# Loading the attention operand stacks in 12 grouped transfers with interleaved rows instead of 24 single ones

## The chip, the cores and the metric

One core of one Trainium2 chip runs the whole program in one launch. The metric is the device time of an execution in microseconds. Engines are called as in the profile: PE (TensorE), DVE (VectorE), ACT (ScalarE), POOL (GpSimd) and SP (SyncE); SP only issues transfers here.

## The reference

A small language model on 8 sequences of 512 tokens with 128 features: a convolution tower, one layer of differential attention, and a mixture of 64 experts with 6 chosen per token. The change lies in attention, whose core is, for 8 heads of 16 features and two maps:

```python
q1 = heads(x @ Q1_w.T);  k1 = heads(x @ K1_w.T + K1_b)
q2 = heads(x @ Q2_w.T);  k2 = heads(x @ K2_w.T + K2_b)
a1 = softmax(einsum('bhqd,bhkd->bhqk', q1, k1) / 4)
a2 = softmax(einsum('bhqd,bhkd->bhqk', q2, k2) / 4)
o  = einsum('bhqk,bhkd->bhqd', a1 - lam * a2, v)
```

Everything is float32 in the reference.

## The kernel before, in words

The program has three phases behind one another, with barriers between them: the tower (until about 440 us), attention together with the router (until about 1102 us), and the experts.

**Scores in parts.** In attention PE computes the scores in bfloat16. Each of the four projections of a batch (j = 0: Q1, 1: K1, 2: Q2, 3: K2) is split into three bfloat16 parts, high, middle and low, which together hold the float32 value. ACT writes the high part (split, L917), POOL or DVE takes the rest (take_rest, L1035, L1174), ACT writes the middle part (middle, L922), and POOL the low one (low, L1039). They lie in `parts[:, j % 2, part, :]`. A score is then the sum of six products: high x high, high x middle, middle x high, middle x middle, high x low, low x high. To get it from one matmul, the operands are stacked: 6 x 16 = 96 rows (partitions) of a stack hold, for each term, the 16 features of one part; the Q stack's term k is part `Q_PART[k]` and the K stack's is `K_PART[k]`. The first map's stacks take the partitions 0 to 95; the second map's take 64 to 111 for terms 0 to 2 and 16 to 63 for terms 3 to 5 (term_row). Two further rows of a Q stack hold the maxima of the scores, split in two, and two rows of ones in the K stack subtract them. The matmul at L786 uses all rows; the one at L771 uses only the 48 rows of the first three terms, for the maxima.

**The way through DRAM.** The features of a projection lie as (feature of head, head) on 128 partitions, so a row of a stack, one feature of all 8 heads with 512 tokens each, is 8 KB in one piece only in DRAM. SP stores the three parts of a projection in one transfer of 384 KB (keep_parts, L632) and, once it has landed, loads the stack with one transfer for each term, 16 partitions of 8 KB (load_stack, L641). There are two sets of four stacks, one for each parity of the batch, and 8 batches.

**Order of the work.** A step is (t, g): batch t, group g of four groups of 16 units. In step (t, g) PE runs, unit by unit, the 16 maxima matmuls of group g of batch t (stage M), the 16 score matmuls of two groups earlier (stage X, at L786), the products with V, and at fixed units the projections of batch t + 1 (F) and the tail of batch t - 1 (T, R). DVE reduces each maxima matmul (L1224), ACT takes the exponential of each score tile (L954). After a group's maxima PE transposes them at its fourth unit (L799), DVE splits them (L1194, L1189), and SP stores them (L671) and loads them into the rows of the Q stacks (L674). SP's order is written out by hand: in each step first the maxima rows of the group before; then in g = 1 the stores of j = 0 and 1 of the next batch; in g = 2 the store of j = 2, the loads of j = 0, 1 and 2, the store of j = 3 and the loads of j = 3. SP stands still while it waits for the landing of a store. PE waits for all four stacks of a batch at the first unit of (t, 0), which is called a hand-over below; in the first batch it waits for j = 0, 1 at unit 0 and for j = 2, 3 at unit 8. All transfers of SP go through one queue onto the same 16 DMA engines; POOL issues the scatter of the routed rows (L1081) by its own queue.

Of the kernel before, what the change touches and what calls it, by code (L numbers as in the profile page):

```python
# [10 lines left out]
ALU = mybir.AluOpType  # L11
ACT = mybir.ActivationFunctionType
# [3 lines left out]
B, S, D = 8, 512, 128  # L16
# [406 lines left out]
HEADS, HD = 8, 16  # L423
# [1 line left out]
GROUPS = 4  # L425
UNITS = 16
TERMS = 6
Q_PART = (0, 0, 1, 1, 0, 2)
K_PART = (0, 1, 0, 1, 2, 0)
KT = TERMS * HD  # L430
KM = KT + 2
NR = 11
# [2 lines left out]
MAX_TERMS = 3  # L435
# [1 line left out]
K_ROWS = (KM, 64 + MAX_TERMS * HD)  # L437


def term_row(m, k):  # L440

    return k * HD if m == 0 else (64 + k * HD if k < MAX_TERMS else (k - MAX_TERMS + 1) * HD)


def attention_constants(nc, ctx):
# [29 lines left out]
def attention(nc, io, X, H2, Z2, picks, picked, dram, consts, consts_in, passed, over):  # L475
# [7 lines left out]
    with ExitStack() as ctx:  # L483
# [23 lines left out]
        q32 = sb("q32", [P, S])  # L507
        rest = sb("rest", [P, S])
        parts = sb("parts", [P, 2, 3, S], BF16)
        stack = [[sb(f"stack{p}{j}", [P, HEADS, S], BF16) for j in range(4)] for p in range(2)]  # L510
# [49 lines left out]
        psB, psC = bank("psB"), bank("psC")  # L560
# [28 lines left out]
        loaded = [sem(f"loaded{j}") for j in range(4)]  # L589

        sp_passed, pool_passed, act_passed, dve_passed = passed
# [34 lines left out]
        @block.sync  # L626
        def _(sp):
            def keep_parts(b, j):
                sp.wait_ge(parts_ready, 4 * b + j + 1).then_inc(sp_passed, 1)
                if not (isinstance(b, int) and b == 0):  # L630
                    sp.wait_ge(loaded[j], 16 * TERMS * b).then_inc(sp_passed, 1)
                sp.dma_start(dram["parts"][j].rearrange("a p t -> p a t"), parts[:, j % 2]).then_inc(stored[j], 16)  # L632

            def load_stack(b, j, par):
                sp.wait_ge(stored[j], 16 * b + 16).then_inc(sp_passed, 1)
                if not (isinstance(b, int) and b < 2):

                    sp.wait_ge(smm_done, 4 * UNITS * (b - 1)).then_inc(sp_passed, 1)
                for k in range(TERMS):
                    part = (Q_PART, K_PART)[j % 2][k]  # L640
                    sp.dma_start(stack[par][j][term_row(j // 2, k):term_row(j // 2, k) + HD],  # L641
                                 dram["parts"][j, part].rearrange("(d h) t -> d h t", h=HEADS)
                                 ).then_inc(loaded[j], 16)


            def first():
                keep_parts(0, 0)
                keep_parts(0, 1)
                load_stack(0, 0, 0)
                keep_parts(0, 2)  # L650
                load_stack(0, 1, 0)
                keep_parts(0, 3)
                sp.wait_ge(stack_cleared, 4).then_inc(sp_passed, 1)
                load_stack(0, 2, 0)
                load_stack(0, 3, 0)
                sp.wait_ge(consts_ready, 2).then_inc(sp_passed, 1)
                for p in range(2):
                    for j in (1, 3):
                        sp.dma_start(stack[p][j][MAXIMA_AT[j // 2]:MAXIMA_AT[j // 2] + 2].rearrange("a h (n c) -> a (h n) c", c=P),
                                     ones[0:KM - KT, :].unsqueeze(1).to_broadcast([KM - KT, HEADS * QT, P])  # L660
                                     ).then_inc(ones_rows, 16)

            def step(t, g, par):
                if has(t, g, "Mprev"):

                    n, b, gg, flip = at(t, g, 1)
                    p = par ^ flip
                    sp.wait_ge(rows_ready, n + 1).then_inc(sp_passed, 1)
                    if not (isinstance(n, int) and n == 0):
                        sp.wait_ge(rows_loaded, 32 * n).then_inc(sp_passed, 1)  # L670
                    sp.dma_start(dram["rows"].rearrange("a u t -> u a t"), mp[:]).then_inc(rows_stored, 16)  # L671
                    sp.wait_ge(rows_stored, 16 * n + 16).then_inc(sp_passed, 1)
                    for m in range(MAPS):
                        sp.dma_start(stack[p][2 * m][MAXIMA_AT[m]:MAXIMA_AT[m] + 2, 2 * gg:2 * gg + 2, :],  # L674
                                     dram["rows"][:, 8 * m:8 * m + 8, :].rearrange("a (h q) t -> a h (q t)", h=2)
                                     ).then_inc(rows_loaded, 16)
                if has(t, g, "F"):
                    if g == 1:
                        keep_parts(t + 1, 0)
                        keep_parts(t + 1, 1)  # L680
                    if g == 2:
                        keep_parts(t + 1, 2)
                        load_stack(t + 1, 0, 1 - par)
                        load_stack(t + 1, 1, 1 - par)
                        load_stack(t + 1, 2, 1 - par)
                        keep_parts(t + 1, 3)
                        load_stack(t + 1, 3, 1 - par)

            run(sp, step, first)

        @block.tensor
        def _(pe):
# [39 lines left out]
            def step(t, g, par):  # L732
# [17 lines left out]
                for u in range(UNITS):  # L750
                    if has(t, g, "M"):
                        if (t, g) == (0, 0):
                            if u % 8 == 0:
                                for j in (0, 1) if u == 0 else (2, 3):
                                    pe.wait_ge(loaded[j], 16 * TERMS * (t + 1))
                            slots = (u,)
                        else:
                            if g == 0 and u == 0:
                                for j in range(4):
                                    pe.wait_ge(loaded[j], 16 * TERMS * (t + 1))  # L760
                            slots = (u, u + 1) if u % 2 == 0 else ()
                        if slots:
                            m = 4 * UNITS * t + UNITS * g + slots[-1]
                            if m >= 3:
                                pe.wait_ge(max_ready, m - 2)
                        for s in slots:
                            m = 4 * UNITS * t + UNITS * g + s
                            mp_, i = scores_at(t, g, s)
                            h, q = 2 * g + i // 4, i % 4
                            r = 64 * mp_  # L770
                            pe.matmul(ps_m[m % 3][:], stack[par][2 * mp_][r:r + MAX_TERMS * HD, h, q * P:(q + 1) * P],  # L771
                                      stack[par][2 * mp_ + 1][r:r + MAX_TERMS * HD, h, :], start=True, stop=True
                                      ).then_inc(mxmm_done, 1)
# [110 lines left out]
        def _(act):  # L884
# [21 lines left out]
            def split(b, j):  # L906

                n = 4 * b + j
                act.wait_ge(proj_done, n + 1)
                if not (isinstance(n, int) and n == 0):  # L910
                    act.wait_ge(rest_ready, n)
                if not (isinstance(n, int) and n < 2):
                    act.wait_ge(stored[j ^ 2], (16 * b if j < 2 else 16 * b + 16))
                bias = {"bias": kbias[:, j:j + 1]} if j % 2 else {}
                f = ACT.Identity if j % 2 else ACT.Copy
                act.activation(q32[:], psC[:], f, **bias)
                act.activation(parts[:, j % 2, 0, :], psC[:], f, **bias).then_inc(hi_ready, 1)  # L917

            def middle(b, j):
                n = 4 * b + j  # L920
                act.wait_ge(rest_ready, n + 1)
                act.activation(parts[:, j % 2, 1, :], rest[:], ACT.Copy).then_inc(mid_ready, 1)  # L922

            def values(b, par):
                act.wait_ge(v_done, b + 1)
# [75 lines left out]
        def _(pool):  # L1001
# [29 lines left out]
            def take_rest(b, j):  # L1031

                pool.wait_ge(hi_ready, 4 * b + j + 1).then_inc(pool_passed, 1)
                pool.wait_ge(parts_ready, 4 * b + j).then_inc(pool_passed, 1)
                pool.tensor_tensor(rest[:], q32[:], parts[:, j % 2, 0, :], ALU.subtract).then_inc(rest_ready, 1)  # L1035

            def low(b, j):
                pool.wait_ge(mid_ready, 4 * b + j + 1).then_inc(pool_passed, 1)
                pool.tensor_tensor(parts[:, j % 2, 2, :], rest[:], parts[:, j % 2, 1, :], ALU.subtract  # L1039
                                   ).then_inc(parts_ready, 1)  # L1040

            def first():
# [96 lines left out]
        def _(dve):  # L1139
# [29 lines left out]
            def take_rest(b, j):  # L1169
                n = 4 * b + j  # L1170
                dve.wait_ge(hi_ready, n + 1)
                if not (isinstance(n, int) and n == 0):
                    dve.wait_ge(parts_ready, n)
                dve.tensor_tensor(rest[:], q32[:], parts[:, j % 2, 0, :], ALU.subtract).then_inc(rest_ready, 1)  # L1174

            def first():
                for part in range(3):
# [731 lines left out]
```

## Time and profile before

| | |
|---|---|
| median of 3 runs | 1518.56 us (1518.21 to 1522.41) |
| the profiled execution | 1516.85 us |
| its span | 1514.8 us |
| mean granted clock of PE | 0.933 |
| busy: PE, DVE, ACT, POOL | 1326.2, 1005.4, 702.4, 534.7 us |
| DMA moved in all | 168.80 MB |
| maxima matmuls L771 | 512, 110.7 us busy |
| score matmuls L786 | 512, 200.3 us busy |
| stack loads L641 | 192 issues of 128 KB |

The profile is of one execution. A wait is put down to what ended it; "issue" is time in which an engine waited for nothing that the profile shows. Times on the timeline are from the span's start. The DMA share is the mean busy share of the core's 16 DMA engines, where a busy engine may be moving much or little, so it is read together with the GB/s.

### The profile page before, as it was taken

Reading aid. Unit: us, or ns where it says so; the run is one execution under the profiler, and the core shown is the slowest. Engines: PE = TensorE matmul, PEld = TensorE weight load, DVE = VectorE, ACT = ScalarE, POOL = GpSimd, SP = SyncE. Lnnn points to the kernel's source line nnn. Section 1 sums busy time; section 2 is a strip of 40 time slices with the busy share of each in tenths; the row PEclk is TensorE's granted clock in tenths of the full one; section 3 lists DMA queues with packets and bytes.
Section 4 is the critical chain, followed back from the end, with each engine's and each line's share of the span. In section 5 each row is a group of like instructions: output and inputs, shape, how many; then the busy total and the mean of one; then the engine's idle time right before and its main releaser. Section 6 shows DMA issues by size and latency. Waiting matters only on the chain. (4 is left out here: it accounts for less than half of the span.)

```text
span 1514.8 us, 26460 instructions
## 1 busy us (share of the span) xinstructions
PE 1326.2 (88%) x8628; PEld 800.1 (53%) x8628; DVE 1005.4 (66%) x2235; ACT 702.4 (46%) x1330; POOL 534.7 (35%) x607
## 2 busy tenths in 40 slices
PE   6999999999965879787787979798489999999995
PEld 5999999999951223222222323222246665544442
DVE  6566666666563658777786868685347775577775
ACT  3433343334422558676675757576244444322221
POOL 2221122111212212366666666646100000277774
PEclk9999999999975789998999989899689999999998
DMA  7950000000006425171707070700078888567798
GB/s 219 405 217 1 0 0 0 0 0 0 1 1 127 84 44 106 33 136 34 147 32 129 28 125 28 120 8 10 0 260 288 285 282 282 188 186 185 188 183 95
DMA packets 99820, 168.80 MB, mean 111 GB/s; under 512 B 20143, under 2 KB 61494, under 8 KB 96534
## 3 DMA queue, kind: packets, MB, share of 16 engines
q1 hardware_dynamic: 90518, 152.18, 35.7%
q0 software_dynamic: 9216, 15.58, 6.8%
q8 instruction: 41, 0.67, 0.2%
q14 instruction: 45, 0.37, 0.1%
HBM read 95.97 MB, written 74.97 MB: 113 GB/s over the span
## 5 line engine op out<-in xcount | busy, mean ns | idle before, releaser
L1224 DVE TENSOR_REDUCE nm<-ps_m 128x1 f32<-128x512 f32 x512 | 336.2, 680 | 118.9 <-PE ps_m L771 116.7
L954 ACT ACTIVATE ex<-ps_e 128x512 f32<-128x512 f32 x512 | 295.7, 599 | 170.8 <-PE ps_e L786 163.7
L1823 POOL DMA_INDIRECT got<-expert_out,idx x144 | 141.4, 982 | 260.2 <-DMA expert_out<-yt 216.7
L786 PE MATMUL ps_e<-stack 98*128 98x512 bf16 (+1 forms) x512 | 200.3, 402 | 21.1 <-ACT ex L954 11.2
L209 PE MATMUL y<-conv_w,X 128*128 (+1 forms) x1536 | 183.3, 277 | 0.0
L771 PE MATMUL ps_m<-stack 48*128 48x512 bf16 x512 | 110.7, 415 | 81.8 <-DMA stack<-parts_scratch 64.7
L209 PE MATMUL y<-conv_w,hidden 128*128 (+1 forms) x1536 | 182.0, 275 | 0.0
L209 PEld LDWEIGHTS y<-conv_w,X 128*128 128x128 f32 x1536 | 178.0, 193 | 0.0
L209 PEld LDWEIGHTS y<-conv_w,hidden 128*128 128x128 f32 x1536 | 176.6, 192 | 0.0
L161 POOL TENSOR_TENSOR X<-X,gb 128x512 f32<-128x512 f32 x64 | 66.5, 1039 | 305.9 <-PE y L209 305.9
L1081 POOL DMA_INDIRECT dispatched<-R,sidx x144 | 142.7, 991 | 63.8 <-issue 48.8
L368 DVE TENSOR_REDUCE sumsq<-sq 128x4 f32<-128x512 f32 x128 | 87.7, 685 | 98.1 <-ACT sq L268 98.1
L786 PEld LDWEIGHTS ps_e<-stack 98*128 98x128 bf16 (+1 forms) x512 | 48.2, 98 | 197.2 <-ACT ex L954 124.6
L746 PE MATMUL ps_o<-ex,Vx 128*32 128x512 f32 x1024 | 143.3, 632 | 2.7 <-ACT ex L954 0.7
L268 ACT ACTIVATE sq<-y 128x512 f32<-128x512 f32 x128 | 76.5, 598 | 143.3 <-PE y L209 143.3
L771 PEld LDWEIGHTS ps_m<-stack 48*128 48x128 bf16 x512 | 25.7, 94 | 174.9 <-issue 97.4
L1682 ACT ACTIVATE act_g<-pg 128x512 f32<-128x512 f32 x66 | 39.4, 597 | 132.5 <-PE pg L1600 129.6
L380 DVE TENSOR_TENSOR z_tower<-y,rstd 128x512 f32<-128x512 f32 x128 | 88.5, 691 | 7.4 <-DVE rstd L374 0.3
L169 PE MATMUL t<-ident_t,z_tower 128*128 128x128 f32 x544 | 81.5, 273 | 4.1 <-DVE z_tower L362 2.3
L273 ACT ACTIVATE std<-sumsq,eps_tower 128x4 f32<-128x4 f32 x128 | 38.1, 297 | 99.0 <-DVE sumsq L368 99.0
L1702 DVE TENSOR_TENSOR hid<-pu,act_g 128x384 f32<-128x384 f32 x64 | 35.6, 556 | 70.1 <-ACT act_g L1656 70.0
L1650 ACT ACTIVATE xT<-px 128x384 f32<-128x384 f32 x128 | 56.1, 488 | 55.9 <-PE px L1560 55.7
(214 smaller groups left out, 1976.1 us busy)
## 6 DMA issues: line engine op xcount, KB each, us to landing
dispatched<-zrow SPq DMA_DIRECT2D x48, 512.0 KB, 5.5
stack<-parts_scratch SPq DMA_DIRECT2D x192, 128.0 KB, 4.7
rows<-dispatched SPq DMA_DIRECT2D x32, 768.0 KB, 5.2
expert_out<-yt SPq DMA_DIRECT2D x32, 768.0 KB, 3.8
gates_spread<-dense_gates SPq DMA_DIRECT2D x128, 128.0 KB, 3.6
parts_scratch<-parts SPq DMA_DIRECT2D x32, 384.0 KB, 2.7
wgu<-in_experts_gu SPq DMA_DIRECT2D x64, 128.0 KB, 2.0
wdn<-in_experts_down SPq DMA_DIRECT2D x64, 64.0 KB, 1.8
```

Source lines behind the costliest of these rows:

```text
L169: last = pe_.transpose(dst[:, q * P:(q + 1) * P], src[:, q, :], ident[:])
L209: last = pe_.matmul(ps_y[c % RING][:, q, :], src[:, s, q * P + t:q * P + t + P], W[:, layer, n, t, :], start=(t == 0), stop=(t == TAPS - 1))
L268: act.activation(sq[:, c % 2, :], ps_y[c % RING][:].rearrange("p q d -> p (q d)"), ACT.Square).then_inc(sq_ready, 1)
L368: dve.tensor_reduce(sumsq[:, c % RING, :], sq[:, c % 2, :].rearrange("p (q d) -> p q d", q=QT), AX.X, ALU.add).then_inc(sumsq_ready, 1)
L380: dve.tensor_tensor(z[:, c % RING], ps_y[c % RING][:], rstd[:, c % RING, :].unsqueeze(2).to_broadcast([P, QT, D]), ALU.mult).then_inc(z_re ...
L746: last = pe.matmul(ps_o[32 * j:32 * j + 32, :], Vx[p][:, c, 2 * gg + j % 2, :], ex[:, 4 * (c % 2) + j, :], start=(c == 0), stop=(c == QT - 1))
L771: pe.matmul(ps_m[m % 3][:], stack[par][2 * mp_][r:r + MAX_TERMS * HD, h, q * P:(q + 1) * P], stack[par][2 * mp_ + 1][r:r + MAX_TERMS * HD, ...
L786: pe.matmul(ps_e[u % 2][:], stack[p][2 * m_ + 1][0:K_ROWS[m_], h, c * P:(c + 1) * P], stack[p][2 * m_][0:K_ROWS[m_], h, :], start=True, st ...
L954: act.activation(ex[:, 4 * (c % 2) + u % 4, :], ps_e[u % 2][:], ACT.Exp, scale=float(HD) ** -0.5).then_inc(exp_done, 1)
L1081: pool.indirect_dma_start(dram["rows_x"], bass.IndirectOffsetOnAxis(ap=sidx[:, q, k:k + 1], axis=0), R[par][:, q, :], None, bounds_check=E ...
L1224: dve.tensor_reduce(nm[:, g % 2, col:col + 1], ps_m[m % 3][:], AX.X, ALU.max, negate=True).then_inc(max_ready, 1)
L1823: pool.indirect_dma_start(got[m % NG][:, k, :], None, dram["rows_y"], bass.IndirectOffsetOnAxis(ap=idx[:, m, k:k + 1], axis=0)).then_inc(g ...
```

## The change

The three parts of a projection are laid down in another order for K than for Q (`PLACE`: high, middle, low for Q; low, middle, high for K). A stack is then loaded in three transfers in place of six (`STACK_LOADS`: first term, first part or None, count). For Q: the high part twice by a broadcast source over 32 partitions, the middle part over 16, and all three parts over 48. For K: middle and high over 32, high over 16, and low, middle, high over 48. Within a transfer the rows are interleaved: partition `count * feature + i` holds part i of that feature, in the same way in both stacks, so that the same six products are summed. The bytes written are the same: 96 partitions x 8 KB for each stack.

```diff
-Q_PART = (0, 0, 1, 1, 0, 2)
-K_PART = (0, 1, 0, 1, 2, 0)
+PLACE = ((0, 1, 2), (2, 1, 0))
+STACK_LOADS = (((0, None, 2), (2, 1, 1), (3, 0, 3)), ((0, 1, 2), (2, 2, 1), (3, 0, 3)))
...
-def term_row(m, k):
-
-    return k * HD if m == 0 else (64 + k * HD if k < MAX_TERMS else (k - MAX_TERMS + 1) * HD)
+def term_rows(m, k, count):
+
+    first = k * HD if m == 0 else (64 + k * HD if k < MAX_TERMS else (k - MAX_TERMS + 1) * HD)
+    return slice(first, first + count * HD)
...
-                    sp.wait_ge(loaded[j], 16 * TERMS * b).then_inc(sp_passed, 1)
+                    sp.wait_ge(loaded[j], 16 * len(STACK_LOADS[j % 2]) * b).then_inc(sp_passed, 1)
...
-                for k in range(TERMS):
-                    part = (Q_PART, K_PART)[j % 2][k]
-                    sp.dma_start(stack[par][j][term_row(j // 2, k):term_row(j // 2, k) + HD],
-                                 dram["parts"][j, part].rearrange("(d h) t -> d h t", h=HEADS)
-                                 ).then_inc(loaded[j], 16)
+                image = dram["parts"][j].rearrange("a (d h) t -> d a (h t)", h=HEADS)
+                for k, part, count in STACK_LOADS[j % 2]:
+                    if part is None:
+                        src = image[:, 0:1].to_broadcast([HD, count, HEADS * S])
+                    else:
+                        src = image[:, part:part + count]
+                    sp.dma_start(stack[par][j][term_rows(j // 2, k, count)].rearrange("p h t -> p (h t)"), src).then_inc(loaded[j], 16)
```

The other changed lines put `len(STACK_LOADS[j % 2])` (3) for `TERMS` (6) in PE's waits, and `PLACE[j % 2][0]`, `[1]`, `[2]` for the slots 0, 1, 2 of the high, middle and low part in split, middle, take_rest and low.

## Rows read from the trace of the kernel before

**Rows 1.** Page, part 2: DMA busy tenths and GB/s in 40 slices
```profile
DMA  7950000000006425171707070700078888567798
GB/s 219 405 217 1 0 0 0 0 0 0 1 1 127 84 44 106 33 136 34 147 32 129 28 125 28 120 8 10 0 260 288 285 282 282 188 186 185 188 183 95
```

**Rows 2.** Chain that ended last, first piece: start us, us, what
```profile
1102.34 3.90 DMA wdn<-in_experts_down
```

**Rows 3.** Waits of PE: us in total, times, longest us
```profile
PE ps_m L771 <- DMA stack<-parts_scratch: 64.7, 9, 8.6
PE ps_m L771 <- DVE nm L1224: 15.2, 43, 0.8
...
PE ps_e L786 <- DMA stack<-maxima_scratch: 8.0, 7, 1.4
```

**Rows 4.** Timeline of PE: start us, us, what [idle before <-releaser]
```profile
477.25 1.98 PE L771 MATMUL ps_m<-stack 48*128 48x512 bf16 x4 [8.21 <-DMA stack<-parts_scratch]
...
486.37 4.36 PE L771 MATMUL ps_m<-stack 48*128 48x512 bf16 x8 [4.17 <-DMA stack<-parts_scratch]
...
544.86 0.61 PE L771 MATMUL ps_m<-stack 48*128 48x512 bf16 x2 [8.55 <-DMA stack<-parts_scratch]
546.50 1.03 PE L786 MATMUL ps_e<-stack 98*128 98x512 bf16 x2 [1.03 <-DMA stack<-maxima_scratch]
...
613.73 0.61 PE L771 MATMUL ps_m<-stack 48*128 48x512 bf16 x2 [5.77 <-DMA stack<-parts_scratch]
615.48 1.03 PE L786 MATMUL ps_e<-stack 98*128 98x512 bf16 x2 [1.14 <-DMA stack<-maxima_scratch]
```

**Rows 5.** Timeline of SP, loads and stores of one hand-over
```profile
585.25 10.03 SPq L641 DMA_DIRECT2D stack<-parts_scratch  x18
595.47 0.38 SPq L632 DMA_DIRECT2D parts_scratch<-parts  x1
605.80 2.62 SPq L641 DMA_DIRECT2D stack<-parts_scratch  x6
608.60 0.32 SPq L671 DMA_DIRECT2D maxima_scratch<-mp  x1
613.75 0.53 SPq L674 DMA_DIRECT2D stack<-maxima_scratch  x2
```

**Rows 6.** Windows: busy us (x) per engine, granted clock, DMA share, GB/s; tower last
```profile
588.00:604.00 16.00, 15.29 (x89) 4.57 (x83) 14.47 (x36) 11.17 (x20) 1.69 (x3) 1.00 1.01 144
...
614.00:620.00 6.00, 4.86 (x18) 0.86 (x17) 3.62 (x12) 2.10 (x4) 1.34 (x3) 0.52 0.01 3
...
60.00:70.00 10.00, 10.00 (x92) 10.00 (x91) 7.09 (x14) 5.30 (x10) 1.04 (x1) 1.00 1.02 406
```

**Rows 7.** Timeline of POOL: its last operation on the parts of j = 3
```profile
587.71 1.16 POOL L1039 TENSOR_TENSOR parts<-rest,parts 128x512 bf16<-128x512 f32 x1 [1.48 <-ACT parts L922]
```

**Rows 8.** Page, part 6: DMA issues, KB each, median us to landing
```profile
stack<-parts_scratch SPq DMA_DIRECT2D x192, 128.0 KB, 4.7
...
parts_scratch<-parts SPq DMA_DIRECT2D x32, 384.0 KB, 2.7
wgu<-in_experts_gu SPq DMA_DIRECT2D x64, 128.0 KB, 2.0
```

**Rows 9.** Timeline of PE: transposes of the maxima, fourth unit of a group
```profile
526.33 0.28 PE L799 MATMUL psB<-ident,nm 128*16 128x128 f32 x1
...
550.81 0.42 PE L799 MATMUL psB<-ident,nm 128*16 128x128 f32 x1
...
596.39 0.27 PE L799 MATMUL psB<-ident,nm 128*16 128x128 f32 x1
...
619.79 0.29 PE L799 MATMUL psB<-ident,nm 128*16 128x128 f32 x1
...
1028.57 0.27 PE L799 MATMUL psB<-ident,nm 128*16 128x128 f32 x1
...
1043.49 0.27 PE L799 MATMUL psB<-ident,nm 128*16 128x128 f32 x1
```

More of the change, by code:

```diff
@@ L754, in step @@
                                 for j in (0, 1) if u == 0 else (2, 3):
-                                    pe.wait_ge(loaded[j], 16 * TERMS * (t + 1))
+                                    pe.wait_ge(loaded[j], 16 * len(STACK_LOADS[j % 2]) * (t + 1))
                             slots = (u,)
@@ L759, in step @@
                                 for j in range(4):
-                                    pe.wait_ge(loaded[j], 16 * TERMS * (t + 1))
+                                    pe.wait_ge(loaded[j], 16 * len(STACK_LOADS[j % 2]) * (t + 1))
                             slots = (u, u + 1) if u % 2 == 0 else ()
@@ L916, in split @@
                 act.activation(q32[:], psC[:], f, **bias)
-                act.activation(parts[:, j % 2, 0, :], psC[:], f, **bias).then_inc(hi_ready, 1)
+                act.activation(parts[:, j % 2, PLACE[j % 2][0], :], psC[:], f, **bias).then_inc(hi_ready, 1)
             def middle(b, j):
@@ L921, in middle @@
                 act.wait_ge(rest_ready, n + 1)
-                act.activation(parts[:, j % 2, 1, :], rest[:], ACT.Copy).then_inc(mid_ready, 1)
+                act.activation(parts[:, j % 2, PLACE[j % 2][1], :], rest[:], ACT.Copy).then_inc(mid_ready, 1)
             def values(b, par):
@@ L1034, in take_rest @@
                 pool.wait_ge(parts_ready, 4 * b + j).then_inc(pool_passed, 1)
-                pool.tensor_tensor(rest[:], q32[:], parts[:, j % 2, 0, :], ALU.subtract).then_inc(rest_ready, 1)
+                pool.tensor_tensor(rest[:], q32[:], parts[:, j % 2, PLACE[j % 2][0], :], ALU.subtract).then_inc(rest_ready, 1)
             def low(b, j):
                 pool.wait_ge(mid_ready, 4 * b + j + 1).then_inc(pool_passed, 1)
-                pool.tensor_tensor(parts[:, j % 2, 2, :], rest[:], parts[:, j % 2, 1, :], ALU.subtract
+                pool.tensor_tensor(parts[:, j % 2, PLACE[j % 2][2], :], rest[:], parts[:, j % 2, PLACE[j % 2][1], :], ALU.subtract
                                    ).then_inc(parts_ready, 1)
@@ L1173, in take_rest @@
                     dve.wait_ge(parts_ready, n)
-                dve.tensor_tensor(rest[:], q32[:], parts[:, j % 2, 0, :], ALU.subtract).then_inc(rest_ready, 1)
+                dve.tensor_tensor(rest[:], q32[:], parts[:, j % 2, PLACE[j % 2][0], :], ALU.subtract).then_inc(rest_ready, 1)
             def first():
```

## The prediction

> **What bounds the kernel now.** I read the page first, then the chain, PE's waits, PE's and SP's timelines, and last the windows. The page's slices show the stretch that the change touches, the attention phase: slices 13 to 28, where the DMA engines are busy at 7 tenths in every second slice and move only 106 to 147 GB/s; before and behind it the same engines move 405 and 288 GB/s at 9 and 8 tenths [rows 1]. The chain of work that ended last begins at 1102.34 us [rows 2], where the expert phase starts behind a barrier. It says nothing of attention, but whatever moves the end of attention moves the end of the kernel by as much, since nothing of the expert phase's start overlaps it. So the question is what PE waits for in attention. By far the largest wait is "stack<-parts_scratch", 64.7 us in 9 times; VectorE's maxima are at 15.2 and the loads of the maxima rows at 8.0 [rows 3].
>
> The timeline of PE shows where the nine lie: two in the first batch (8.21 and 4.17 us), and one at each of the seven hand-overs from one batch to the next, where PE reads the next batch's stacks for the first time [rows 4]. The longest of the seven is 8.55 us and the shortest 5.77; together they are 64.7 - 8.21 - 4.17 = 52.3 us. Right behind each stands a second wait of about 1.1 us, for the maxima rows (8.0 us for seven). In between PE is dense: 15.29 of 16 us busy, while VectorE has 14.47 [rows 6]. So attention is bound by PE with VectorE close behind, and at each hand-over by the transfers.
>
> Why are the transfers late? In SP's timeline of one hand-over [rows 5] the three stacks j = 0, 1, 2 are 18 transfers, issued from 585.25 on. The store of the parts of j = 3 is issued at 595.47, and its last operand had been finished by POOL at 587.71 + 1.16 = 588.87 [rows 7]. That store lands only at 605.80, when the six loads of j = 3 can be issued, and PE starts at 613.73, 7.9 us later. In all this time the 16 DMA engines are busy without a gap, a share of 1.01, but at 144 GB/s [rows 6]. The j = 3 store simply stands behind 18 slow transfers. 128 KB at 144 GB/s is 0.91 us. The other way round: from the first issue to the store's landing pass 20.55 us, less 2.7 for the store alone (its median landing [rows 8]) and 1 for the way of the first load leaves 16.9 for 18. I use **0.94 us for one transfer of 16 partitions**.
>
> Are they slow for their bytes or their shape? In the tower the same engines, as busy (1.02), store 406 GB/s out of 128 partitions, and in the expert phase, where most are loads onto 128, they do 288 at 8 tenths [rows 1]; a 128 KB weight load over 128 partitions lands in 2.0 us where a stack load of 128 KB takes 4.7 (median, queueing in it) [rows 6, 8]. What differs is the 16 partitions, each of which takes 8 KB: 8 KB in 0.94 us is 8.7 GB/s to a partition, and 16 of them make 140. The bytes don't change here; the partitions under one transfer do.
>
> **The change, part by part.** The instructions on PE, VectorE, ScalarE and POOL stay the same in number, shape and order; the parts only lie in another slot of the same buffer, and the six products of a score are summed in another order over the 96 rows. I cost that at nothing: the same 48-row and 96-row matmuls. The maxima rows, the ones rows and the stores are as before, and so are the bytes: a broadcast source writes the same 32 x 8 KB as two transfers did. The thresholds of the waits fall from 96 to 48 a batch; no wait is added or moved.
>
> *Issue.* A stack goes from six issues to three. Six take 2.62 us on SP [rows 5], 0.44 each; in a hand-over SP is freed 9 x 0.44 = 4 us earlier for j = 0 to 2. The store of j = 3 is issued at about 590 in place of 595.47. Alone that is worth nothing, as the store stands behind the data anyway.
>
> *Data.* The unknown is what 32 or 48 partitions take. Lower end: the 0.94 us of 16, since no partition takes more than its 8 KB, and 48 x 8 KB at 406 GB/s is 0.97 (1.09 by the loads' 288 at 0.8). Upper end: bytes at 140 GB/s, 1.87 and 2.81 us, which is no change at all. I take the lower end, because the tower's row shows that these engines can do 406, so something other than engine or bytes holds them to a third of it, and only the partition count differs that much. Then a stack takes 0.94 + 0.94 + 0.97 = 2.85 us in place of 5.64. Three stacks: 8.4 us saved ahead of the j = 3 store. Behind it: 2.8 us more. The new stacks are whole 11.2 us earlier than now.
>
> *At the hand-over.* PE came to its wait between 5.77 and 8.55 us before the data, so 11.2 us cover all seven, with 2.6 to 5.4 us to spare: **52.3 us**. The maxima rows are next: their store is issued right behind the j = 3 loads (608.60) and lands behind them, and their own loads (613.75) release PE 1.7 us later [rows 4, 5]. That chain moves by the same 11.2 us, and PE's demand for it comes about 0.6 us after the first one. The spare is 1 to 4 us, so most of the **8.0 us** goes too; I leave 3 us of new waits in it.
>
> *Clock.* While PE stood still its granted clock fell from 1.00 to 0.52 in the following 6 us, where 0.5 is the lower of its two levels (1.2 GHz) [rows 6]. The transposes of the maxima mark the fourth unit of each group: across the last hand-over, which has no loads to wait for, they are 1043.49 - 1028.57 = 14.9 us apart; across the one shown 619.79 - 596.39 = 23.4, across the longest 24.5 [rows 9]. Over 23.4 that is 8.5 lost, of which 5.77 + 1.14 are waits, so 1.6 are clock; over 24.5 it is 9.6, all of it waits (8.55 and 1.03). I take the mean, 0.8 a hand-over: **6 us** for seven.
>
> *First batch.* Here the loads of j = 0 and 1 are two stacks with a store between, 2 x 2.8 us shorter, but POOL's and ScalarE's parts set the issues, so I take 4 of the 8.21; the second wait shifts with it and keeps about its length: **4 us**. Both ends: 2 and 8.
>
> *What is late next.* With the pause gone VectorE, 90% busy, has none either, and the chain bn_stats, POOL's rstd and normalisation to PE's transposes at the tenth unit loses the slow clock that gave it slack. I charge 5 us for such new waits over seven hand-overs; ends 0 and 14 (2 us each).
>
> **Sum.** 52.3 + 8.0 + 6 + 4 = 70.3, less 3 and 5, is 62 us. The profiled execution took 1516.85 us (span 1514.8), so 1454.5; the median of the runs shown is 1518.56, 1.7 above it. I predict 1456.
>
> A rule speaks against the full sum. In the rows, 16 partitions get 140 GB/s and 128 get 406; nothing between is shown. The Trainium skill (SBUF — State Buffer, "Door 1: The DMA port swizzle") says that the rate goes with the DMA ports that the partitions reach, four for 16 partitions at about 27 GB/s each, eight for 32, and that partitions 0 to 63 reach no more than 0 to 31. By that page the one 48-partition transfer of the second map (partitions 16 to 63) would gain least, and by its figures the sum would be an estimate of about 44 us, time 1475. That the measured 144 is above the page's 109 for four ports speaks for a milder effect. What I price below from rows is that case.
>
> **Rivals.**
> 1. *Wider transfers are only partly faster.* Some limit is shared by groups of partitions, so that a grouped transfer takes 1.25 us and that of the second map's 48 partitions two of 0.94 and more. Three stacks then take 12.2 us, 4.7 saved, and j = 3 saves 0.9: 5.6 in all. Left of the seven waits: 52.3 - 7 x 5.6 = 13.1, with the maxima's 8.0 and half of the clock's 6. The gain is 70.3 - 24 = 46, less 2 for new waits: 1475. For it: 8.7 GB/s a partition is a rate that I have only for 16. It is faster too, and inside my range; 0.16, with outcomes from 1465 to 1500.
> 2. *The rate goes by bytes.* Each engine works through its two or three rows so that at any time still one set of 16 partitions (or one source row, read twice) is under way, or reading is the limit. Then 9 transfers take 16.9 us, the store lands at 605.8 and PE waits as before; only issue time falls, which was hidden. 1517 to 1520. For it: the share of 1.01 shows that no engine idles, which more partitions alone don't change. Against: 406 GB/s at the same share. 0.08.
> 3. *Slower: a grouped transfer runs on few engines.* The source is (16, count, 8 KB), the destination 16 x count partitions; if the work is dealt by the count, two or three engines do it. One engine does 406/16 = 25 GB/s, so 32 or 48 rows take 5.2 us each, a stack 11.4 in place of 5.6, four stacks 23 us more before each hand-over: 7 x 23 = 161 us, about 1680. It decides as soon as a grouped transfer uses fewer than about six engines, where it becomes longer than the two or three it replaces. Against: 16 stands first in the source. 0.04.
> 4. *The change does not do what it says* (the grouped transfers are cut into the old ones again when built): the DMA issues would still be 192, time unchanged. 0.02, counted as same.
>
> **How the numbers follow.** The main case has 0.70 and its own range 1443 (all 70 us, the first batch at its upper end of 8) to 1465. Rival 1 adds 0.16. 1443 to 1486 takes in main case and most of rival 1, leaving some 0.17 outside. Within 0.3%, 4.6 us, which is about what a measurement of this kernel can tell from no change: rivals 2 and 4, 0.10. Slower: 0.04 and a hundredth for a mishap I don't name. Faster: 0.85.
>
> **What would show it.** 96 issues of "stack<-parts_scratch" in place of 192. A DMA rate well above 144 GB/s at a share near 1.0, or the same rate over a shorter stretch, between the first stack load and the landing of the j = 3 store; that store landing some 12 us after the first load's issue in place of 20.5. PE's wait for the stacks from 64.7 to about 12, all of it in the first batch; maxima transposes 15 to 16 us apart across hand-overs; no stretch at a granted clock near 0.5 there. Wrong would be: the landing still 20 us behind (rival 2), stall of 1 to 4 us left at each hand-over (rival 1), the share of DMA engines below 0.5 during the loads and longer stalls (rival 3), or stalls gone but the transposes across a hand-over still over 20 us apart, with the idle time under VectorE or POOL.

## The result and the profile after

The changed kernel takes 1477.99 us (median of 4 runs, 1477.32 to 1480.61) where the kernel before takes 1520.49 beside it (4 runs): a ratio of 0.9724 with the 95% interval 0.9701 to 0.9746, so 42 us less. The profiled execution took 1478.16 us with a span of 1475.1, 39.7 shorter than before. That lies in the range of the forecast, 22 us above its value of 1456, and outside the main case's own range of 1443 to 1465; it is close to the place that the first rival named (1475).

The page's part 2, DMA busy tenths and GB/s in 40 slices, of the changed kernel; the attention phase is again slices 13 to 28:

```profile
DMA  7960000000005244161605153300188888567798
GB/s 211 406 248 1 0 0 0 0 0 0 0 1 122 58 81 104 35 145 34 151 32 133 53 105 82 72 8 8 64 283 283 283 285 282 171 190 188 183 180 96
```

Beside [rows 1], the busy slices are at 5 or 6 tenths in place of 7, for the same bytes. What PE waits for (us in total, times, longest):

```profile
PE ps_m L774 <- DMA stack<-parts_scratch: 23.9, 9, 5.5
...
PE ps_e L789 <- DMA stack<-maxima_scratch: 9.8, 7, 1.6
...
PE psC L698 <- POOL R L1131: 2.5, 2, 2.1
```

The wait for the stacks fell from 64.7 to 23.9 us [rows 3], the one for the maxima rows rose from 8.0 to 9.8, and the one for POOL's R is 2.5 (2.1 before). PE's timeline, with the first batch and the first two hand-overs, whose waits were the longest and the shortest before [rows 4]:

```profile
473.01 1.98 PE L774 MATMUL ps_m<-stack 48*128 48x512 bf16 x4 [5.51 <-DMA stack<-parts_scratch]
...
483.05 4.36 PE L774 MATMUL ps_m<-stack 48*128 48x512 bf16 x8 [5.08 <-DMA stack<-parts_scratch]
...
535.30 0.39 PE L774 MATMUL ps_m<-stack 48*128 48x512 bf16 x2 [2.07 <-DMA stack<-parts_scratch]
537.05 1.03 PE L789 MATMUL ps_e<-stack 98*128 98x512 bf16 x2 [1.35 <-DMA stack<-maxima_scratch]
538.01 0.61 PE L774 MATMUL ps_m<-stack 48*128 48x512 bf16 x2
...
599.94 0.39 PE L774 MATMUL ps_m<-stack 48*128 48x512 bf16 x2 [1.26 <-DMA stack<-parts_scratch]
601.71 0.60 PE L789 MATMUL ps_e<-stack 98*128 98x512 bf16 x2 [1.37 <-DMA stack<-maxima_scratch]
```

5.51 + 5.08 = 10.6 us of the 23.9 are the first batch (12.4 before), so the seven hand-overs have 13.3 left of 52.3. All seven still wait, 1.26 to 3.36 us each. SP's timeline of the first hand-over:

```profile
511.96 5.61 SPq L646 DMA_DIRECT2D stack<-parts_scratch  x9
517.76 0.44 SPq L633 DMA_DIRECT2D parts_scratch<-parts  x1
527.61 1.75 SPq L646 DMA_DIRECT2D stack<-parts_scratch  x3
529.55 0.44 SPq L674 DMA_DIRECT2D maxima_scratch<-mp  x1
535.30 0.53 SPq L677 DMA_DIRECT2D stack<-maxima_scratch  x2
```

There are 9 issues and 3 in place of 18 and 6. From the first load's issue to the landing of the j = 3 store (which lets the 527.61 loads go) pass 15.65 us; in the kernel before it was 20.55 in the hand-over of [rows 5] and 21.6 in this one. From there to PE's start pass 7.69 us, and this is the surprise: it was 7.9 to 8.1. Over all seven hand-overs the means are 16.6 us in place of 21.7, and 7.6 in place of 8.0, so, counted from the first load's issue, the stacks are whole 5.5 us earlier. The windows (busy us per engine, granted clock, DMA share, GB/s): the whole stretch of the nine loads, which begins with the store of j = 2 still under way, a part of it with loads alone, and the last three loads:

```profile
512.00:524.00 12.00, 11.81 (x69) 3.47 (x61) 8.69 (x16) 9.56 (x18) 2.32 (x2) 1.00 0.98 216
515.00:523.00 8.00, 7.86 (x45) 1.81 (x44) 6.13 (x10) 6.15 (x11) 1.17 (x1) 1.00 1.02 208
529.00:534.00 5.00, 4.16 (x25) 0.83 (x17) 4.11 (x10) 3.29 (x6) 0.00 (x0) 1.00 0.85 159
```

and the kernel before in the same hand-over, with loads alone, first of j = 0 to 2, then of j = 3:

```profile
518.00:534.00 16.00, 15.59 (x88) 4.17 (x86) 12.89 (x24) 11.97 (x23) 1.16 (x1) 1.00 1.01 132
538.00:543.50 5.50, 0.00 (x0) 0.00 (x0) 0.00 (x0) 0.00 (x0) 0.00 (x0) 0.80 0.93 130
```

The engines are as busy, 1.02 against 1.01, and move 208 GB/s in place of 132. So the transfers did get faster, by a factor of about 1.6 over the nine, not 2, and the three of j = 3 by 1.2 (159 against 130 GB/s), of which only 0.4 us is left between landing and PE's start.

### The profile page after: what moved, and what is told of

It is laid out like the page before. It is cut to its first block and busy times, and to the rows that moved or that the text cites. A ratio compares the mean times of both kernels' runs of the same rounds, so it can differ in the third digit from the quotient of the medians.

```text
span 1475.1 us, 26364 instructions
## 1 busy us (share of the span) xinstructions
PE 1324.8 (90%) x8628; PEld 799.2 (54%) x8628; DVE 1005.1 (68%) x2235; ACT 702.7 (48%) x1330; POOL 534.6 (36%) x607
## 5 line engine op out<-in xcount | busy, mean ns | idle before, releaser
L789 PE MATMUL ps_e<-stack 98*128 98x512 bf16 (+1 forms) x512 | 200.5, 403 | 23.3 <-ACT ex L957 11.7
L774 PE MATMUL ps_m<-stack 48*128 48x512 bf16 x512 | 109.7, 412 | 41.0 <-DMA stack<-parts_scratch 23.9
```

What stands on the lines that cost most here:

```text
L789: pe.matmul(ps_e[u % 2][:], stack[p][2 * m_ + 1][0:K_ROWS[m_], h, c * P:(c + 1) * P], stack[p][2 * m_][0:K_ROWS[m_], h, :], start=True, st ...
```

## The experiments

"Before" drifts from chip to chip between 1520 and 1530 us, so results are compared by their ratio to the kernel before in the same series. Two theories were put against each other. Theory A, formed from the 7.69 us: partitions that lie 32 apart within one half (0 to 63 or 64 to 127) share a way into the memory and take turns, others don't. Theory B, the one of the forecast: each transfer costs the 8 KB of one partition, whatever its width.

**Splitting the widest transfer, in one map at a time.** The second map's 48 partitions are 16 to 63, where 16 to 31 and 48 to 63 lie 32 apart in one half; the first map's are 48 to 95, where no two do so in one half (48 and 80 lie in different ones). The table of transfers is given for each j, and the last entry is cut:

```diff
-... (3, 0, 3))
+... (3, 0, 2), (5, 2, 1))
```

> The changed kernel (1478 us), but the 48-partition transfer of the second map's stacks (partitions 16 to 63) is two transfers, 32 and 16 partitions. Theory A (partitions p and p + 32 take turns on one path, so this transfer already costs about two): nothing lost; from the landing of the j = 3 store to PE's start still 7.7 us, 1478 +- 3 us. Theory B (a transfer costs the 8 KB of one partition, 0.94 us, whatever its width): 0.9 us more for each of j = 2 and j = 3, so 1.9 us at each of seven hand-overs, 1491 us, and 8.6 us from landing to start.

> The changed kernel, but the 48-partition transfer of the first map's stacks (partitions 48 to 95) is two, 32 and 16. Theory A: partitions 48 to 63 and 64 to 95 share no path, so this one is cheap and splitting it costs about 1 us for each of j = 0 and 1: first load issue to landing of the j = 3 store from 15.6 to 17.6 us, 1478 + 14 = 1492 us. Theory B: the same 1491. Only together with the split of the second map it tells them apart.

Measured: split in the second map 1477.99 us, ratio 0.9680 (0.9645 to 0.9714), not slower than the changed kernel's 0.9724, the intervals overlap; split in the first map 1489.37 us, ratio 0.9774 (0.9740 to 0.9808). In the same series the extra transfers cost 11.4 us more in the first map's stacks than in the second's. SP's timeline, first of the second map's split, then of the first's:

```profile
513.99 6.23 SPq L649 DMA_DIRECT2D stack<-parts_scratch  x10
...
529.86 2.63 SPq L649 DMA_DIRECT2D stack<-parts_scratch  x4
```

```profile
514.22 6.86 SPq L649 DMA_DIRECT2D stack<-parts_scratch  x11
...
531.20 1.76 SPq L649 DMA_DIRECT2D stack<-parts_scratch  x3
```

First issue to landing is 15.87 and 16.98 us (15.65 unsplit). With PE's starts,

```profile
536.98 0.39 PE L777 MATMUL ps_m<-stack 48*128 48x512 bf16 x2 [1.46 <-DMA stack<-parts_scratch]
```

```profile
538.88 0.61 PE L777 MATMUL ps_m<-stack 48*128 48x512 bf16 x2 [3.59 <-DMA stack<-parts_scratch]
```

landing to start is 7.1 and 7.7 us. These are the first hand-overs. Over all seven the means are 16.5 and 7.4 us for the second map's split, 18.0 and 7.5 for the first map's, against 16.6 and 7.6 unsplit. Cutting the second map's transfer costs nothing on either side of the landing; cutting the first map's two costs 1.4 us ahead of it. Theory B asked for the same loss in both and falls.

**Undoing one map.** Six single transfers for one map's stacks, the grouped three for the other's (in the table of transfers: `((0, 0, 1), (1, 0, 1), (2, 1, 1), (3, 0, 1), (4, 1, 1), (5, 2, 1))` for Q, `((0, 1, 1), (1, 2, 1), (2, 2, 1), (3, 0, 1), (4, 1, 1), (5, 2, 1))` for K).

> Only the first map's stacks in grouped transfers, the second map's in six of 16. Theory A: the second map gained little (landing to start 7.7 in place of 8.0 us), so this loses 0.3 for j = 3 and 0.3 to 1 for j = 2 at each hand-over: 1478 + 2 to 9 = 1480 to 1487 us. Theory B: 2.8 us for each of the two stacks, 5.6 x 7 = 39 us: 1517 us.

> Only the second map's stacks in grouped transfers, the first map's in six of 16. Theory A: nearly all of the gain is gone, 2.5 us for each of j = 0 and 1: first issue to landing back to about 20.5 us, 1478 + 35 = 1510 to 1516 us. Theory B: the gain splits evenly over the two maps, 1498 us if the gain of 42 us is halved.

Measured: without the second map 1496.73 us, 0.9824 (0.9795 to 0.9854); without the first 1509.48 us, 0.9910 (0.9878 to 0.9942). Alone, the first map's grouping is worth 1.8%, the second's 0.9%, together 2.7%, which is what the change brings. So two thirds come from the first map. Neither theory had the sizes: for undoing the second map theory A asked for 9 us at most and theory B for 39, and about 15 were measured; for the first map theory A asked for at least 32 and theory B for 20, and 28 were measured.

Part of the difference between the maps is their place in the queue, which these runs change along with the map: j = 0, 1 and 2 stand ahead of the j = 3 store, j = 3 alone behind it. By the means over seven hand-overs, undoing j = 0 and 1 puts the landing 4.4 us later (21.1), 2.2 for each; undoing j = 2 puts it 1.5 later (18.1); undoing j = 3 makes landing to start 0.6 longer (8.2). So at like place the first map's stacks gain more, but by half as much again and not by twice.

**Only the order of single transfers.** The kernel before, with its 24 transfers:

```diff
-                for k in range(TERMS):
+                for k in ((0, 2, 1, 3, 4, 5), (0, 2, 1, 3, 5, 4))[j // 2]:
```

> The kernel before (24 transfers of 16), only the order of the six within a stack changed, so that neighbours lie 32 partitions apart: first map 0, 32, 16, 48, 64, 80, second map 64, 96, 80, 16, 48, 32. Theory A (partitions 32 apart share a path and take turns): neighbouring transfers overlap less, 0.5 to 1.5 us later at each hand-over, 1524 to 1532 us. Theory B (partition alone): 1520 +- 2 us, no change.

Measured 1537.83 us, ratio 1.0106 (1.0086 to 1.0127): slower by 16 us, more than expected, with the same bytes, the same partitions and the same issues. PE's wait:

```profile
PE ps_m L771 <- DMA stack<-parts_scratch: 82.6, 9, 10.7
```

82.6 in place of 64.7 us. This needs no grouping at all: neighbours in the queue that go to partitions 32 apart in one half cost more than neighbours that don't. It is the clearest sign for theory A. The order also changes which parts neighbours read from DRAM, but for Q from 0, 0, 1, 1 to 0, 1, 0, 1 and for K the other way round, so a cost on the reading side would be expected to cancel; it was not run by itself.

**Rows not interleaved.** The source of a grouped transfer as (count, 16, 8 KB), for the broadcast one too:

```diff
-                image = dram["parts"][j].rearrange("a (d h) t -> d a (h t)", h=HEADS)
+                image = dram["parts"][j].rearrange("a (d h) t -> a d (h t)", h=HEADS)
...
-                        src = image[:, 0:1].to_broadcast([HD, count, HEADS * S])
+                        src = image[0:1].to_broadcast([count, HD, HEADS * S])
...
-                        src = image[:, part:part + count]
+                        src = image[part:part + count]
```

> The changed kernel with the rows not interleaved: the source of a grouped transfer is (count, 16, 8 KB), so partition 16 x i + feature holds part i, as in the kernel before; 12 transfers of 32, 16 and 48 partitions as in the changed one. Few-engines theory: the work is dealt by the outer count, so two or three of the 16 DMA engines carry a grouped transfer at 25 GB/s each; 5.2 us for each, 11.4 for a stack; 30 us more at each hand-over and 25 in the first batch: about 1700 us, DMA share far below 1. Rival (dealt by the 32 or 48 destination partitions): as the changed kernel, 1478 +- 5 us.

Measured 1547.46 us in one run (the kernel before 1522.0): worse than no grouping, yet far from 1700. Neither expectation holds. SP's timeline and PE's start:

```profile
522.00 4.65 SPq L646 DMA_DIRECT2D stack<-parts_scratch  x9
526.84 0.38 SPq L633 DMA_DIRECT2D parts_scratch<-parts  x1
546.90 1.23 SPq L646 DMA_DIRECT2D stack<-parts_scratch  x3
```

```profile
553.54 0.61 PE L774 MATMUL ps_m<-stack 48*128 48x512 bf16 x2 [10.47 <-DMA stack<-parts_scratch]
```

The j = 3 store lands 24.9 us after the first load's issue, but the three loads of j = 3 then need only 6.64 us, less than in the changed kernel. Two stretches of the nine loads in the windows, the second of them the earlier one:

```profile
536.00:542.00 6.00, 5.93 (x36) 1.85 (x36) 5.33 (x12) 4.40 (x9) 0.00 (x0) 1.00 0.14 55
523.00:530.00 7.00, 6.82 (x40) 2.34 (x38) 5.06 (x8) 5.66 (x11) 2.31 (x2) 1.00 1.02 186
```

At the beginning the engines are full, and at the end the share is 0.14 with 55 GB/s, which is about two of 16 engines. The K stacks, j = 3 among them, have no broadcast; the Q stacks have one, whose source now begins with a count of 2. So the slow case of the third rival exists, but only for the broadcast transfer with its two copies outermost; part-major transfers without a broadcast are not slow. The size fits as well: two broadcast transfers of 256 KB at 55 GB/s take 9.5 us by estimate, and the landing came 9.3 later than in the changed kernel (24.9 against 15.65). That it is the broadcast was not run by itself.

One thing stays open here. The part-major loads of j = 3 go to the same partitions as the interleaved ones, yet from landing to PE's start they take 6.9 us in the mean of seven hand-overs against 7.6. Theory A says nothing of this difference: the interleaving itself, or the reading side, may cost part of what the grouping could bring.

**What is left at the hand-over.** SP's order in step g = 2:

```diff
                         load_stack(t + 1, 0, 1 - par)
+                        keep_parts(t + 1, 3)
                         load_stack(t + 1, 1, 1 - par)
                         load_stack(t + 1, 2, 1 - par)
-                        keep_parts(t + 1, 3)
                         load_stack(t + 1, 3, 1 - par)
```

> The changed kernel with SP's order changed: the store of the parts of j = 3 is issued behind the loads of j = 0 and ahead of those of j = 1 and 2. If what is left of PE's waits (13.4 us for the stacks at seven hand-overs, 9.8 for the maxima rows) is the store's stand behind nine loads and the gap until the last three are issued, the stacks come 3 to 4 us earlier, the 13.4 us and about half of the 9.8 go: 1478 - 18 = 1460 us (1456 to 1466). If the transfers' data alone is the limit, 12 transfers one behind the other end no earlier: 1475 to 1478 us.

Measured 1477.35 us, 0.9701 (0.9680 to 0.9723): the same as the changed kernel. But not for the reason that the second expectation gives. The waits:

```profile
PE psC L698 <- POOL R L1131: 14.4, 5, 5.4
...
PE ps_m L774 <- DMA stack<-parts_scratch: 11.5, 3, 5.8
...
PE ps_e L789 <- DMA stack<-maxima_scratch: 4.1, 5, 1.6
```

11.5 us for the stacks, of which 11.2 are the first batch: the seven hand-overs are free. In their place PE waits 14.4 us for POOL's R, which is the normalised input of the transposes at a group's tenth unit. POOL's timeline in one such place, and PE's:

```profile
664.17 0.97 POOL L1084 DMA_INDIRECT dispatched<-R,sidx  x1 [0.30 <-issue]
665.45 0.97 POOL L1084 DMA_INDIRECT dispatched<-R,sidx  x1 [0.30 <-issue]
666.44 0.26 POOL L1017 TENSOR_SCALAR tve<-tmv 128x4 f32<-128x4 f32 x1
666.88 1.04 POOL L1019 TENSOR_TENSOR trstd<-tve,half 128x4 f32<-128x4 f32 x1 [0.18 <-POOL tve L1017]
668.14 3.14 POOL L1131 TENSOR_SCALAR R<-h2c,tmv,trstd 128x128 f32<-128x128 f32 x4 [0.22 <-POOL trstd L1019]
```

```profile
671.33 0.70 PE L698 MATMUL psC<-ident,R 128*128 128x128 f32 x4 [2.33 <-POOL R L1131]
671.96 0.61 PE L774 MATMUL ps_m<-stack 48*128 48x512 bf16 x2
```

POOL comes to R straight out of a row of nine scatters, 1.28 us apart, and PE stands 2.33 us until R is there. The time was not lost in the transfers any more; it had changed its place. Beside the changed kernel the waits for stacks and maxima rows fell by 18.1 us (from 33.7 to 15.6), the wait for R rose by 11.9, that for ACT's exponentials by 2.7 (11.7 to 14.4), and PE's busy time by 4.9 (1324.8 to 1329.7) at a granted clock of 0.940 in place of 0.943.

In the other way to the same end the loads of j = 0 and 1 are issued at the end of g = 1 (the two `load_stack` lines moved up, out of g = 2).

> The changed kernel with the loads of j = 0 and 1 moved from g = 2 to the end of g = 1, ahead of the store of the maxima rows of that group; they start about 7 us earlier. If the hand-over is limited by when the loads begin, both waits go: 1478 - 20 = 1458 us (1453 to 1464). Rival: the maxima rows of the next group now stand behind 0.8 MB of loads and PE waits for them in g = 3 instead, 1 to 3 us a batch: 1465 to 1480 us.

Measured 1474.42 us, 0.9692 (0.9670 to 0.9714), above the 1458 expected, and by its interval not told apart from the changed kernel's 0.9724; the wait for R is 7.9 us and that for the maxima rows 8.5, in the same place as before rather than in g = 3 as the rival had it.

**POOL's scatters.** Of the ten scatters that POOL issues behind its parts of g = 2, four go into the gaps between these parts, where it waits for ScalarE:

```diff
                 if g == 2:
+                    if F and sent:
+                        scatter(t - 2, par, 0, 2)
                     if F:
                         low(t + 1, 2)
+                    if F and sent:
+                        scatter(t - 2, par, 2, 3)
+                    if F:
                         take_rest(t + 1, 3)
+                    if F and sent:
+                        scatter(t - 2, par, 3, 4)
...
```

> e7 (store of j = 3 ahead of the loads of j = 1 and 2; 1477 us, its PE waits 14.4 us for POOL's R and no longer for the stacks) with four of POOL's ten scatters of g = 2 issued ahead of and between its operations on the parts of j = 2 and 3, where POOL stood idle, so that R is ready about 5 us earlier. If POOL's dense row of scatters took over as the bound when the transfers let go: the 14.4 us and what follows them in the next two groups go, 1477 - 20 = 1457 us (1452 to 1463). If POOL's lateness was only a consequence of something else (VectorE's bn_stats, ScalarE): 1475 to 1478 us. A cost of the move could be parts of j = 3 later by up to 1 us.

> e8 (loads of j = 0 and 1 at the end of g = 1; 1474 us, 7.9 us of waits for POOL's R, 8.5 for the maxima rows) with the same four scatters moved. If POOL was the bound: 7.9 us and the longer groups behind them go, 1474 - 14 = 1460 us (1455 to 1466); the waits for the maxima rows stay. If not: 1472 to 1475 us.

> The changed kernel with only the four scatters moved, no change of SP's order. If two limits stand one behind the other (the transfers first, POOL 2 to 3 us behind them), moving the scatters alone gives only the 2.5 us of waits for R: 1478 - 3 = 1475 us (1472 to 1478). If POOL were already the bound in the changed kernel: as much as in e9, below 1465 us.

Measured: with the store first 1469.24 us, 0.9611 (0.9576 to 0.9645); with the early loads 1471.85, 0.9627 (0.9597 to 0.9656); alone 1481.26, 0.9687 (0.9658 to 0.9716). Both of the first two are clear of the same without POOL's move (0.9701 and 0.9692), so POOL's row of scatters did bound behind the transfers; alone the move shows nothing beyond the uncertainty. The gains, 0.9% and 0.65% or 14 and 10 us, were smaller than the 20 and 14 expected, since R is still late. With the store first:

```profile
PE ps_m L774 <- DMA stack<-parts_scratch: 11.9, 4, 5.7
...
PE psC L698 <- POOL R L1141: 8.0, 4, 3.7
...
PE ps_e L789 <- DMA stack<-maxima_scratch: 5.5, 5, 1.5
```

8.0 us in place of 14.4. PE's busy time is 7.7 us shorter as well (1322.0 against 1329.7), at a granted clock of 0.948 in place of 0.940. The kernel with both, 0.9611, is the fastest of the study, ahead of the changed one (0.9724).

**Orders without grouping.** The kernel before with the two changes of order of the fastest kernel.

> The kernel before with its 24 transfers of 16 partitions, and only the two changes of order of e9 (store of j = 3 behind the loads of j = 0, four scatters of POOL earlier). If order and grouping attack the same delay from two sides: 24 transfers of 0.94 us after one another, stacks whole 3 to 4 us earlier than before at each hand-over, PE's wait for them from 52 to about 28 us, 0.984 of the time before (0.980 to 0.988). If the order alone did it: as e9, 0.961. If with slow transfers the order is worth nothing: 1.000 +- 0.002.

Measured 1485.45 us, 0.9767 (0.9737 to 0.9797), better than expected. PE's wait for the stacks:

```profile
PE ps_m L771 <- DMA stack<-parts_scratch: 32.8, 8, 8.3
```

Of the 32.8 us 13.9 are the first batch, so in the profiled execution (1492.56 us, the slowest of the five) the hand-overs have 18.9 left of 52.3 where I had expected 28. Most of what the grouping brings (2.8%) can be had from the order of the issues alone (2.3%, with POOL's move in it, whose part was not run without the other); both together give 3.9%, not 5.1, as they shorten the same wait.

## Why the forecast was right and where it was wrong

- *What bounds.* Right: the wait for the stacks at seven hand-overs held the time, and of the 39.7 us by which the span fell 39.0 are that wait.
- *Issue, instructions, bytes.* Right: 96 issues, the busy time of PE, DVE, ACT and POOL within 1.5 us of before. An issue of a grouped transfer took SP 0.58 us (1.75 for three) where I had 0.44, which stays hidden.
- *Data.* The step that failed in its size. I took the lower end, 0.94 us for a transfer of any width, because 128 partitions run at 406 GB/s. In the mean of the seven hand-overs the transfers of three stacks and the store behind them became 5.1 us shorter in place of 8.4 (21.7 to 16.6), and the last stack 0.4 in place of 2.8 (8.0 to 7.6), so the stacks were whole 5.5 us earlier and not 11.2. What I had priced as rival 1, 5.6 us, is nearly the measured value; its 13.1 us of remaining waits are 13.3. The close match of the total is in part luck, as rival 1 had its two terms at 4.7 and 0.9. The row that should have weighed more is that nothing between 16 and 128 partitions was measured: a ratio between two far ends says nothing of what 48 do, and which 48 they are was left to the rival.
- *The shared ports.* The Trainium skill (SBUF — State Buffer, "Door 1: The DMA port swizzle") lets a partition and the one 32 above it in the same half use one port. The runs agree in three places: the second map's stack behind the landing gains only 0.4 us, cutting the second map's 48 partitions costs nothing while cutting the first map's costs 11.4 us more, and single transfers in an order that puts 32-apart neighbours together are 1.1% slower. The estimate by that rule, 1475, was nearer than mine of 1456.
- *Maxima rows.* Wrong: I counted 5 of 8.0 us as gained; with 5.5 us in place of 11.2 they still come behind the stacks, and cost 9.8.
- *Clock.* I counted 6 us. The transposes of the maxima, 23.4 to 26.0 us apart across a hand-over before, are 17.2 to 21.2 apart now, 134.3 against 174.1 us over the seven. Of these 39.8 the waits explain 37.2, so 2.6 are left for the clock. My 6 rested on two of the seven hand-overs: by the same measure (14.9 us apart without a wait) all seven held 9.5 us beyond their waits before, and 6.9 of them are still there. In the first hand-over pauses of 2.07 and 1.35 us still bring matmuls of 0.61 us behind them, where 0.39 is their time at full clock. Over the 8 us that begin 1 us after PE's start the granted clock is 0.57 to 0.66 in six of the seven, and was 0.57 to 0.71 before; only in the second, with the shortest wait (1.26 us), it stays at 1.00. So here a short pause mostly cost as much clock as a long one.
- *First batch.* 1.8 in place of 4 us: the first wait lost 2.7, the second gained 0.9.
- *What is late next.* The name was right, POOL's R, but with the hand-overs still waiting it costs only 0.4 us more than before (2.5 against 2.1), where I had charged 5. How near POOL stood I had not seen: the run with the store first shows that with the hand-overs free PE waits 14.4 us for it. Had the data term been right, the sum would probably still have missed, by POOL.

Rival 2 is ruled out by 208 GB/s at a full share, rival 4 by the 96 issues. Rival 3 did not happen; the run with the rows not interleaved shows that its mechanism exists, for the broadcast transfers.

## What to carry to other kernels

Where DMA engines are fully busy and move little, ask which partitions the transfers in the queue write at the same time, not only how many; put neighbours in the queue on partitions that don't share a way, and cut or widen transfers by that. Before pricing the removal of a wait, look at which engine arrives just behind it: here taking the rest of the wait away was worth nothing until POOL's row of scatters was moved too. And the order of the queue may be worth nearly as much as faster loads: here the j = 3 store behind the loads of one stack and not of three, with POOL's scatters moved, brought 2.3% without any grouping.

## What the runs showed of the hardware

- The order of six 128 KB loads alone, with nothing else changed, moved the kernel by 1.1% (1522 to 1538 us): partitions 32 apart in one half, behind one another, are slow.
- Loads of 16 partitions give 132 GB/s with all engines busy, grouped ones of 16, 32 and 48 partitions 208.
- A pause of PE of about 1.5 to 3.4 us at a hand-over, followed by one of 1.2 to 1.6 us, was followed by a granted clock of 0.57 to 0.66 over 8 us, as low as after pauses of 5.8 to 8.6 us (0.57 to 0.71).
- A source that begins with a broadcast count of 2 leaves a stretch with 0.14 of the engines busy at 55 GB/s. The Trainium skill (DMA: Bandwidth & Descriptors, "Rules for kernel authors") says that a leading broadcast of c copies confines a transfer to at most c engines; the trace agrees, with about 2 of 16. How the part-major transfers without a broadcast were dealt to the engines stays open; they were not slower than the interleaved ones.
